# A graph transformer layer: all probability sums of the last attention pass on GpSimd, reordered pass openings, normed rows spread over more steps

### Which function is being tuned?

```python
q = (q_in @ Wq.T + bq).reshape(B, T, H, HD) * HD ** (-0.5)
k = (kv_in @ Wk.T + bk).reshape(B, S, H, HD)
v = (kv_in @ Wv.T + bv).reshape(B, S, H, HD)
att = jax.nn.softmax(jnp.einsum('bthd,bshd->bhts', q, k), axis=-1)
o = jnp.einsum('bhts,bshd->bthd', att, v).reshape(B, T, D)
return o @ out_w.T + out_b
...
x = x + fused
h2 = _ln(x, norm_mlp_w, norm_mlp_b)
x = x + (gelu(h2 @ mlp_w1.T + mlp_b1) @ mlp_w2.T + mlp_b2)
```

### Which lines change?

`SHARED` loses pass 11: there GpSimd adds both heads, as in the other passes, and VectorE adds in pass 7 alone. The openings of passes 0 and 8 put all maxima ahead of the second query block, then the three value turns, then the turned maxima, and only then the first two scores (before, the turns stood behind those scores). ScalarE and VectorE take their parts in the same order. The ten normed rows are made one for each step, from the fifth step of the last but one unit of pass 11 on, where before they were made two for each step from the sixth step of the last unit on.

```diff
-SHARED = (7, 11)
+SHARED = (7,)
 OPENING = {n: [("K", n, 0), ("K", n, 1), ("K", n, 2), ("Q", n, 0), ("V", n, 0), ("V", n, 1)] + maxima(n, 0)[0:3] + [("V", n, 2)] + maxima(n, 0)[3:6]
-           + [("Q", n, 1)] + maxima(n, 0)[6:] + [("R", n, 0)] + value_turns(n)
+           + maxima(n, 0)[6:] + [("Q", n, 1)] + value_turns(n) + [("R", n, 0)]
            for n in (0, 8)}
-TURNS_BEHIND = 3
...
-        steps += opened[:-TURNS_BEHIND] + [("S", first + x) for x in range(LEAD)] + opened[-TURNS_BEHIND:]
+        steps += opened + [("S", first + x) for x in range(LEAD)]
...
-        XN_AT = {FIRST[11, 4] + 5 + x: (2 * x, 2 * x + 1) for x in range(NT // 2)}
+        XN_AT = {FIRST[11, 3] + 4 + x: (x,) for x in range(NT)}
...
                 query_hi(n, 1)
+                for b in range(3):
+                    value_hi(n, b)
                 row_in(n, 0)
                 query_copy(n, 1)
                 for x in range(LEAD):
                     exponent(first + x)
-                for b in range(3):
-                    value_hi(n, b)
...
-                for task in largest[:6]:
+                for task in largest:
                     maximum(*task[1:])
                 query_lo(n, 1)
-                for task in largest[6:]:
-                    maximum(*task[1:])
```

### What did one profiled run look like?

One profiled execution on the slowest core, in us unless ns is written; L12 is line 12 of the kernel. 1 busy time (PEld: TensorE's weight loads), 2 busy tenths in 40 slices (PEclk: granted clock), 3 DMA queues, 4 the chain that ended last, 5 costly groups with the idle time before them and its releaser, 6 DMA issues.

```text
span 1826.2 us, 32233 instructions
## 1 busy us (share of the span) xinstructions
PE 1648.5 (90%) x10735; PEld 1374.6 (75%) x10735; DVE 1110.7 (61%) x2291; ACT 711.2 (39%) x1346; POOL 849.3 (47%) x815
## 2 busy tenths in 40 slices
PE   1899988976899999999999999899999996899998
PEld 1788756755777888778878887788788774797896
DVE  7778768875556445654554566665456598683332
ACT  1223211115665445556555552465555552220010
POOL 3213001102487658584545456166566587283440
PEclk9899999988999999999999999899999997999999
DMA  3101000011031100030000000000000002121111
GB/s 116 35 7 47 13 1 29 18 43 56 12 125 39 38 19 6 1 131 13 13 12 13 7 1 29 18 13 11 9 7 12 2 18 69 40 75 35 47 35 56
DMA packets 24790, 58.08 MB, mean 32 GB/s; under 512 B 2537, under 2 KB 4805, under 8 KB 24013
## 3 DMA queue, kind: packets, MB, share of 16 engines
q1 hardware_dynamic: 24650, 56.18, 9.3%
HBM read 44.87 MB, written 11.30 MB: 31 GB/s over the span
## 4 chain that ended last, share of the span: by engine, by line
PE 71%; DVE 10%; issue 6%; POOL 4%; ACT 4%; DVEq 2%; DMA 2%; SPq 0%; POOLq 0%; ACTq 0%
PE ps L2292 13%; PE ps L2408 11%; PE ps L2477 8%; PE ps L2389 6%; PE ps L2076 5%; PE ps L2350 5%; PE ps L2393 5%; PE ps L2506 5%; PE ps L2213 2%; PE ps L2420 2%; PE ps L2089 2%; PE ps L2431 2%; ACT p_raw L1385 2%; DVE max_part L1815 1%; DMA tok_a<-in_x 1%
## 5 line engine op out<-in xcount | busy, mean ns | idle before, releaser
L1815 DVE TENSOR_REDUCE max_part<-ps 125x2 f32<-125x500 f32 x520 | 327.8, 674 | 203.8 <-PE ps L2350 179.4
L1385 ACT ACTIVATE p_raw<-ps 125x500 f32<-125x500 f32 x520 | 297.2, 586 | 276.9 <-PE ps L2393 266.3
L1093 POOL TENSOR_TENSOR p_sum<-p_sum,p_raw 125x500 f32<-125x500 f32 (+1 forms) x200 | 221.5, 1107 | 222.5 <-ACT p_raw L1385 216.0
L2408 PE MATMUL ps<-p_raw,v_rows 125*64 125x250 f32 x2080 | 247.3, 379 | 0.0
L1095 POOL TENSOR_TENSOR p_sum<-p_sum,p_raw 125x500 f32<-125x500 f32 (+1 forms) x200 | 217.2, 1086 | 15.7
L2408 PEld LDWEIGHTS ps<-p_raw,v_rows 125*64 125x64 f32 x2080 | 142.9, 137 | 72.9 <-issue 3.6
L1655 DVE TENSOR_SCALAR onehot<-iota_h,win_key,key_t 125x320 f16 x453 | 176.6, 390 | 0.5 <-issue 0.5
L2350 PE MATMUL ps<-k_both_a,q_both_a 128*125 128x250 f32 x520 | 143.9, 293 | 23.2 <-issue 9.1
L2389 PE MATMUL ps<-q_both_a,k_both_a 128*125 128x250 f32 x520 | 154.4, 317 | 9.6 <-issue 5.5
L2292 PE MATMUL ps<-xa_hi,w_hi 128*128 128x418 f32 (+1 forms) x448 | 149.8, 334 | 14.5 <-POOL w_lo L958 9.1
L1654 DVE TENSOR_SCALAR onehot<-iota_h,low_t 125x125 f16 x453 | 128.5, 284 | 47.4 <-issue 26.3
(11 more groups left out here) (398 smaller groups left out, 3776.0 us busy)
## 6 DMA issues: line engine op xcount, KB each, us to landing
w_raw<-in_w_mlp SPq DMA_DIRECT2D x32, 256.0 KB, 2.6
w_raw<-in_w_gps SPq DMA_DIRECT2D x16, 256.0 KB, 2.5
w_raw<-in_w_tp SPq DMA_DIRECT2D x16, 256.0 KB, 2.5
w_raw<-in_w_sp SPq DMA_DIRECT2D x12, 256.0 KB, 2.6
w_raw<-in_w_cr SPq DMA_DIRECT2D x12, 256.0 KB, 2.6
d_xt<-xb_hi SPq DMA_DIRECT2D x1, 2508.0 KB, 9.4
d_xt<-xb_lo SPq DMA_DIRECT2D x1, 2508.0 KB, 15.0
xa_hi<-d_xt SPq DMA_DIRECT2D x1, 2508.0 KB, 9.6
```

What stands on the lines that cost most here:

```text
L1093: pool.tensor_tensor(total, total, halves[0], ALU.add).then_inc(s_add, 1)
L1385: act.activation(p_raw[:, g % PR, :], ps[0:TOK, g % 2, 0:4 * TOK], ACT.Exp, scale=SCALE).then_inc(s_exp, 1)
L1815: dve.tensor_reduce(part[:, y, :, j], ps[0:TOK, bank, 0:4 * TOK].rearrange("p (h k) -> p h k", h=2), AX.X, ALU.max)\
L2408: ins = pe.matmul(ps[r, bank, 0:2 * TOK], v_rows[:, n % 2, kt, h, :], p_raw[:, (g - 1 + h) % PR, cols], start=(b == 0 and x == 0), stop=last)
```

### What were the times without the change?

| | before |
|---|---|
| time, median of 3 | 1829.27 us (1827.99 to 1830.91) |
| profiled execution: its own time, its span | 1828.18 us, 1826.2 us |
| granted TensorE clock, mean | 0.968 |
| PE busy | 1648.5 us (90%) |
| DVE busy | 1110.7 us (61%) |
| POOL busy | 849.3 us (47%) |
| ACT busy | 711.2 us (39%) |
| chain that ended last, by engine | PE 71%, DVE 10%, issue 6%, POOL 4%, ACT 4% |

### What was predicted before the run?

The prediction took VectorE and TensorE's order to bound the openings, and VectorE, then GpSimd after the change, the last pass's end. Terms of 5 and 4 us made 9 us less: 1820.5 us, range 1813.5 to 1827.5.

### Faster or slower?

New time over old: 0.9968, so close to no change.

| | before | after |
|---|---|---|
| time, median | 1828.63 us (6 runs, 1827.06 to 1830.91) | 1822.86 us (6 runs, 1819.42 to 1824.66) |
| profiled execution: its own time, its span | 1828.18 us, 1826.2 us | 1821.54 us, 1819.5 us |
| DVE busy | 1110.7 us | 1083.4 us |
| POOL busy | 849.3 us | 866.0 us |
| chain, by engine | PE 71%, DVE 10%, POOL 4% | PE 70%, DVE 8%, POOL 6% |

The ratio is 0.9968, 95% interval 0.9957 to 0.9979: 5.8 us faster, where 8.8 were forecast.

What follows compares the result with a forecast made beforehand.

Steps and rivals of the forecast that it cites:

- Step 1: At the two openings, maxima ahead of the second query block and value turns in TensorE's wait save 2.5 us each, 5 in all.
- Step 2: At the end of the last pass, all adds on GpSimd save 3 us and normed rows leaving the chain about 1: 4 us.
- the last two normed rows leave the chain: At the end of the last pass, VectorE's last two normed rows no longer stand in the chain: about 1 us.
- The forecast's way to a slower kernel: Last pass: GpSimd's adds end 7 us after VectorE's did, MLP held up, openings give only 2 us: 1834 us; slower 0.08.

### Why was the prediction right in direction and high in size?

The forecast was 1820.5 us, 8.8 us less than the 1829.3 known then for the kernel before; the median came at 1822.86, 5.8 us less than the 1828.63 of all six runs of before, inside the range of 1813.5 to 1827.5, and the interval of the ratio (0.9957 to 0.9979) leaves out 1. Of its two terms one held and one failed.

The main cause of the measured gain is the place of four of the ten row maxima in the two openings. Before, TensorE made the second query block ahead of them, and VectorE had to wait for ScalarE's half of that block's split into planes, make its own half, and only then take the last four maxima, which gate the first score. With only these maxima put ahead of the second query block, and nothing else changed, the kernel takes 1822.62 us against 1827.96, ratio 0.9965 (0.9952 to 0.9977). That is as much as the whole change gives (0.9968) and as much as all of the reordering gives (1822.37 against 1828.22, 0.9965).

Step 1, 5 us from the openings, 2.5 at each: right in sum. The reordered openings alone gave 5.9 us at the medians. The second opening keeps 3.9 us (289.85 us from its first maximum to the first exponent of the last pass before, 285.93 after), where 2.5 were forecast. The first keeps 1.2 us by the same kind of count in the profile of the kernel after, but 2.7 in those of the openings alone and of the maxima alone. The forecast had the first scores about 1 us sooner and the third about 3; in the second opening the first exponent came 1.6 us sooner behind the first maximum, the third 3.8.

The mechanism was only half named. The forecast gave a part of the gain to the value turns (the transposes of the value tiles on TensorE), moved from behind the first two scores into the wait for the maxima, and took their 2.14 us at face value. But the turns cost 2.14 us only where they ran at a low clock, and the forecast had no term for the clock. In the kernel before TensorE was busy 0.6 of the 5 us ahead of the first score of the second opening; the granted clock was 0.78 there and 0.53 in the next 5 us, near the lower of its two levels, 1.2 GHz, and a matmul of a score took 0.21 us. With the maxima ahead the longest idle stretch of TensorE shrank from 3.94 to 0.88 us (1.93 with the turns moved too), the granted clock stayed at 1.00 (2.4 GHz), a matmul took 0.12 us and the turns 1.09, without having been moved. Of the 4.2 us by which the third exponent came sooner with the maxima alone ahead, 2.3 were won before the first score started (8.9 us behind the first maximum instead of 11.2) and 1.9 behind it, where the same instructions ran at the higher clock.

In the same 44 us around the second opening the profiles of the two kernels without the reordering show a clock of 0.91 and 0.92, and five of the six with the maxima ahead 1.00. The sixth shows 0.96, with 0.66 in 5 us behind its first scores, although its opening has the same order as four of the others and the same idle stretch of 1.93 us; it keeps 2.4 us, not 3.9. The first opening differs in the same way: in the 5 us from 465 us on, the clock was 0.50 in the two kernels without the reordering. In three of the six others it was 0.66 to 0.68, and these kept 1.0 to 1.2 us; in the other three it was 0.93 to 1.00, and these kept 2.3 to 2.8. So the clock can still fall behind the shorter wait, and what an opening gains goes with it from one execution to the next; what decides between the two is not shown. The Trainium skill, "TensorE: Matmul & The Clock Gate", section "What's actually happening", says that the gate follows how busy TensorE has lately been; these rows agree.

Step 2, 4 us from the end of the last pass: this step failed. Before the change GpSimd added the probabilities of one head of the pass and VectorE those of the other, and VectorE also normed ten rows of the residual around its last adds. The forecast said that GpSimd, with all adds, becomes the limit and ends its adds 6 to 9 us later than before, some 3 us ahead of VectorE's last add of before (1543.3 us), and that the normed rows leave the chain, for 1 us more. With the adds moved and the rows spread, but the openings left as they were, the kernel takes 1827.75 us against 1828.22, ratio 0.9997 (0.9988 to 1.0006): no gain. The adds were not what failed: counted from the first exponent of the pass, GpSimd ended them at 72.9 us before and at 79.1 in that kernel, 6.2 us later, and 5.3 us ahead of VectorE's last add of before (84.4). On the clock of the kernel before that is 1538.0 us; the forecast's 1539 to 1541 should have read from 1537.8, as 6 us were added to 1531.8. What failed is "the last two normed rows leave the chain". All ten entered it. Their load is issued behind a wait for GpSimd's first split of the output weights, at 1504.4 us in that kernel, and takes 24.0 us; VectorE's program now reaches the first row before the load has landed, stands still until 1528.4, and needs 12.8 us for ten rows. The reciprocals of the last two units come behind them, the last one 85.7 us behind the first exponent of the pass, against 85.6 before. In the kernel before the first row started only at 1529.4 us, behind the fourth unit's reciprocal, and waited for nothing. Spreading the rows over more steps of the program did not spread them in time, since the load, not the step, set their start. The trace of the kernel before already showed these rows to be the costly part: 4.28 us of them stood directly ahead of VectorE's last two adds.

Two runs show the rows' price and what stands behind them. The kernel after with the ten rows left out takes 1816.9 us, some 5 us less than with them by the ratios (0.9940 against 0.9968 to the kernel before). Leaving them out also takes away the wait for their load. With all work done, but their load issued 13 us earlier, at 1486.3 us, it takes 1819.3 us (0.9951); the stretch from the first exponent of the pass to the output projection falls from 90.1 to 86.0 us, and the chain then runs from GpSimd's last add over TensorE's sum to the last reciprocal.

The forecast's way to a slower kernel, in which GpSimd ends its adds 7 us later than VectorE did, did not come: it ended them some 5 us sooner. But that GpSimd becomes the limit holds. With the rows left out, the adds shared between the two engines give 1810.0 us (0.9902) and all adds on GpSimd 1816.9 (0.9940). Moving the adds costs 6.9 us there. In the same 30 us of the pass, from 31.6 us behind its first exponent on, GpSimd is busy 28.75 us and TensorE 24.55 with all adds on GpSimd, and 24.6 and 26.9 with the adds shared. In the change itself this loss does not show, because in both kernels the rows end the pass. That VectorE was busy 28.2 of 30 us before was no proof that it set the pace of the pass: from the first exponent of the last pass to the output projection the kernel took 90.45 us before and 90.09 after.

What stays open: neither the adds nor the place of the rows was changed by itself, so how much of the stall is owed to the rows' earlier steps and how much to their 13 us of work is not separated. Shared adds together with the earlier load, which the two results above point to, were not run.

### What carries over to other kernels?

When work stands late in the chain, ask first what its input waits for: here ten rows bound to a load that landed at 1523 us could not be spread by naming earlier steps, and an in-order engine that reaches them too early holds back everything behind them. Before moving adds from a nearly full engine to another, count the other's busy time with them: GpSimd went to 28.75 of 30 us, and the shared form was 6.9 us faster once the rows were out of the way. In an opening, order each engine's work by what gates the first score, and read durations there with the granted clock beside them, since closing a gap can also make what follows faster.

### What did the runs show of the hardware that was not expected?

The gap of 3.94 us in TensorE's work in the second opening cost more than itself: the granted clock was 0.53 in the 5 us from the first score on, and ten transposes took 2.14 us instead of 1.09. Behind the gap of 1.93 us that the reordered openings leave, the clock was 0.66 to 0.68 over 5 us in some executions and 1.00 in others.

The normed rows, 125x512 in fp32 with one tensor read and two columns of scalars, took on average 1.30 us each (12.99 for ten) beside GpSimd's adds and bias adds, while the shortest of them in the kernel before took 0.54 us. GpSimd's adds beside them hardly changed, 1.15 to 1.23 us, where their mean in the kernel before was 1.16. The Trainium skill, "SBUF — State Buffer", section "Who interferes with whom", says that VectorE's `tensor_scalar` can take a two-port form and then waits for GpSimd, or GpSimd for it, for a whole instruction; the doubled time agrees with it, and no run here tells which form was used.
